# Group norm with patch top-k: another order of the work on GpSimd and ScalarE

## The diff under test

Each engine's set of operations is the same. Two differences of a tile stand ahead of the scatter on GpSimd and the gather stands last; on ScalarE the tile begins with two centred sums, the four slots stand closer to the middle, and the third difference's sum comes after the last slot. `ORDER_FIRST`, for image 0, is also another order.

```diff
-ORDER_FIRST = "p0 a0 v0 a1 p1 a2 v1 a3 a4 p2 v2 a5 a6 v3 a7 v4".split()
-ORDER = "p0 a0 v0 a1 p1 a2 o0 v1 a3 a4 o1 p2 v2 a5 o2 a6 v3 o3 a7 v4".split()
+ORDER_FIRST = "a0 a1 p0 v0 a2 a3 p1 v1 a4 a5 v2 p2 a6 v3 a7 v4".split()
+ORDER = "a0 a1 p0 v0 a2 a3 a4 v1 p1 a5 o0 v2 o1 a6 o2 v3 o3 p2 a7 v4".split()
@@ GpSimd, for each tile
                 n = tile - TILES
-                if n >= 2:
-                    scatter_block(n - 2)
                 wait_loaded(pool, tile)
                 if t == 0 and image:
                     pool.wait_ge(by_band_ready, 2 * image)
                     for k in range(len(placed(tile)) // 2):
                         difference(tile, k)
                     columns_at_edge(tile)
+                    if n >= 2:
+                        scatter_block(n - 2)
                     for k in range(len(placed(tile)) // 2, len(placed(tile))):
                         difference(tile, k)
                     gather_block(n)
                 elif t == LAST:
-                    if n >= 0:
-                        gather_block(n)
                     difference(tile, 0)
                     partition_spread(image)
                     difference(tile, 1)
@@
                     scales(image)
                     difference(tile, 2)
                     columns_at_edge(tile)
-                else:
+                    if n >= 2:
+                        scatter_block(n - 2)
                     if n >= 0:
                         gather_block(n)
+                else:
                     difference(tile, 0)
+                    difference(tile, 1)
                     end_columns(tile)
-                    difference(tile, 1)
+                    if n >= 2:
+                        scatter_block(n - 2)
                     columns_at_edge(tile)
                     difference(tile, 2)
+                    if n >= 0:
+                        gather_block(n)
```

## What the kernel has to compute

```python
def reference(x):
    v = _gn(x)                        # group norm, 32 groups of 8 channels, eps 1e-5
    # score of v: 0.5 * (|horizontal gradient| + |vertical gradient|) + 0.5 * |v|
    ex = conv(v, [-1, 0, 1])          # along the width, zero padding
    ey = conv(v, [-1, 0, 1]^T)        # along the height, zero padding
    s = 0.5 * (abs(ex) + abs(ey)) + 0.5 * abs(v)
    # mean of each 32 x 32 patch; for each of the 64 patch places of an image
    # the 128 channels with the largest means are kept
    sp = s.reshape(n, 256, 8, 32, 8, 32).mean(axis=(3, 5)).reshape(n, 256, 64)
    ranks = argsort(argsort(-sp, axis=1), axis=1)
    mask = ranks < 128
    return x + v * mask               # the mask spread over its patch
```

## The kernel as it stood

| | before |
|---|---|
| time, median of 2 runs | 2411.02 us (2410.64 to 2411.4) |
| profiled execution: its own time | 2417.53 us |
| profiled execution: its span | 2416.4 us |
| VectorE busy | 1695.0 us (70%) |
| ScalarE busy | 1446.0 us (60%) |
| TensorE busy | 1427.4 us (59%) |
| GpSimd busy | 1279.3 us (53%) |
| GpSimd idle ahead of the scatter (L372), waiting for ScalarE's slots (L623) | 601.5 us |
| ScalarE idle ahead of the sum of a difference (L653), waiting for GpSimd (L320) | 590.1 us |
| moved by DMA | 777.02 MB, mean 322 GB/s |

### Its profile

How to read it: one execution, slowest core, us unless ns; L and a number is a source line. 1 busy time by engine, 2 the same in 40 slices (tenths; PEclk the granted TensorE clock), 3 DMA queues, 4 the chain that set the end, 5 groups by cost and what they waited for, 6 DMA issues and landing times.

```text
span 2416.4 us, 15502 instructions
## 1 busy us (share of the span) xinstructions
PE 1427.4 (59%) x3503; PEld 692.3 (29%) x3503; DVE 1695.0 (70%) x3133; ACT 1446.0 (60%) x2377; POOL 1279.3 (53%) x1052
## 2 busy tenths in 40 slices
PE   6777776776666666076676666555766766650000
PEld 3333333433233323033332223232333323220000
DVE  8999999896767777079776767649876867649000
ACT  5656666666666766276566666758666676571243
POOL 5434333554664556176555664466665555554376
PEclk9888888878888888578888888877888888875555
DMA  9999997688999998809989999736768996325987
GB/s 399 395 402 404 402 420 289 278 324 358 374 360 364 361 376 338 344 36 411 391 353 374 372 363 360 281 152 269 307 270 355 366 367 269 131 89 221 368 299 268
DMA packets 94556, 777.02 MB, mean 322 GB/s; under 512 B 17656, under 2 KB 17656, under 8 KB 76032
## 3 DMA queue, kind: packets, MB, share of 16 engines
q1 hardware_dynamic: 20736, 536.88, 54.9%
q0 software_dynamic: 73728, 239.17, 25.8%
HBM read 427.82 MB, written 402.65 MB: 344 GB/s over the span
## 4 chain that ended last, share of the span: by engine, by line
ACT 32%; DVE 21%; POOL 19%; issue 19%; DMA 4%; PE 3%; POOLq 1%; DVEq 1%; another core or an unknown queue 0%; SPq 0%; ACTq 0%
ACT thrown L666 14%; POOL slots L357 10%; ACT slots L623 9%; DVE larger L719 7%; ACT vertical L659 7%; DVE stats L697 6%; POOL place L320 5%; POOL out_dram L372 4%; ACT place L653 3%; DMA slots<-in_x_dram,rows 2%; DVE scratch L834 1%; DVE sums L746 1%; DVE largest L832 1%; PE vertical L537 1%; DVE scratch L835 1%
## 5 line engine op out<-in xcount | busy, mean ns | idle before, releaser
L537 PE MATMUL vertical<-ring,plus 128*128 128x512 f32 (+1 forms) x1280 | 732.3, 657 | 428.6 <-ACT vertical L659 428.2
L539 PE MATMUL vertical<-ring,minus 128*128 128x512 f32 (+1 forms) x1280 | 684.5, 619 | 0.0
L719 DVE SCALAR_TENSOR_TENSOR larger<-ring 128x960 bf16<-128x960 f32 x488 | 651.1, 1371 | 20.3
L697 DVE BATCH_NORM_STATS2 stats<-ring 128x6 f32<-128x512 f32 x1024 | 625.2, 679 | 12.9 <-DMA ring<-in_x_dram 9.4
L372 POOL DMA_INDIRECT out_dram<-slots,rows x256 | 260.5, 1018 | 669.8 <-ACT slots L623 601.5
L666 ACT ACTIVATE thrown<-ring,record 128x1024 bf16<-128x1024 f32 x512 | 583.2, 1139 | 3.1 <-DVE record L708 0.6
L653 ACT ACTIVATE place<-place 128x960 f32<-128x960 f32 x216 | 214.8, 994 | 590.1 <-POOL place L320 590.1
L537 PEld LDWEIGHTS vertical<-ring,plus 128*128 128x128 f32 x1280 | 258.9, 218 | 730.0 <-ACT vertical L659 421.7
L320 POOL TENSOR_TENSOR place<-ring 128x960 f32<-128x960 f32 x192 | 433.9, 2262 | 39.8 <-ACT place L653 17.3
L659 ACT ACTIVATE vertical<-vertical 128x960 f32<-128x960 f32 x320 | 304.8, 952 | 187.2 <-PE vertical L539 186.5
L623 ACT ACTIVATE slots<-slots,offset,factor 128x1024 f32<-128x1024 f32 x256 | 309.9, 1230 | 163.3 <-DMA slots<-in_x_dram,rows 145.2
(11 more groups left out here) (102 smaller groups left out, 1019.9 us busy)
## 6 DMA issues: line engine op xcount, KB each, us to landing
ring<-in_x_dram SPq DMA_DIRECT2D x63, 4096.0 KB, 14.9
out_dram<-ring SPq DMA_DIRECT2D x51, 4096.0 KB, 26.1
out_dram<-ring SPq DMA_DIRECT2D x14, 2048.0 KB, 12.2
out_dram<-in_x_dram SPq DMA_DIRECT2D x12, 2048.0 KB, 55.6
ring<-in_x_dram SPq DMA_DIRECT2D x4, 1024.0 KB, 7.9
slots<-in_x_dram,rows POOLq DMA_INDIRECT x256
out_dram<-slots,rows POOLq DMA_INDIRECT x256
```

Of the source, the lines that this page charges most:

```text
L537: nc.tensor.matmul(v[:, first:end], plus[:], xs[:, first + 2 * PATCH:end + 2 * PATCH], start=True, stop=False)
L539: done = nc.tensor.matmul(v[:, first:end], minus[:], xs[:, first:end], start=False, stop=True)
L697: nc.vector.bn_stats(stats[:, k, :], buffer[:, k * BN:(k + 1) * BN])
L719: nc.vector.scalar_tensor_tensor(out=larger[w % 2][:].rearrange("p (r c) -> p r c", r=PATCH), in0=xs[:, w, :, 2:], scalar=0.0, in1=xs[:, w ...
```

## Measured

The kernel now needs 7.1% less time.

The changed kernel takes 2240.76 us (2238.43 to 2243.1), against 2411.02 us: the ratio is 0.9294 with a 95% interval of 0.9252 to 0.9336, so it is faster by about 7%. The profiled execution took 2243.1 us at a span of 2241.9 us.

The account below looks back on a forecast made before the run. The prediction took one chain through GpSimd and ScalarE to bound images 1 to 3, with DMA or VectorE as next limit. Terms of 75 and 65 us gave about 140 us off 2411: 2272 us, range 2205 to 2340.

Parts of the forecast that it names:

- DMA's images 1 and 2: Tiles of images 1 and 2: DMA becomes the limit, 35 us shrink to about 31, about 75 us over some 28 tiles.
- VectorE's image 3: Tiles of image 3: VectorE and ScalarE limit at about 28 us, some 11 tiles at 6 us, 65 us.
- the rankings: The rankings of the images: they stay as they are, with no gain counted.
- The chain in ordinary tiles: Images 1 to 3: scatters, gathers and first difference run in series with ScalarE, 35.1 us a tile; the change removes scatters and gathers.
- strongest way to the other side: Later gathers in a fuller DMA: ScalarE waits 14 us at its first slot, not 12 at the difference; about 2505 us.
- The end: The last 256 us of the kernel, gathers and scatters alone: they stay as they are.

## Afterwards

### Why the time fell within the forecast range, and which steps of the forecast missed

The forecast was 2272 us (2205 to 2340); measured were 2240.76 us against 2411.02. The direction held, and the gain came out 30 us larger, but the sum was right only in total, and that was luck: its two terms, DMA's images 1 and 2 and VectorE's image 3, were each about twice too large, and the largest part of the gain was in a step that it had set to nothing without a row to show it.

**Main cause: the step ahead of each ranking.** The forecast left the rankings as they were. In fact 115.4 of the 174.2 us gained up to VectorE's last record of image 3 came from the three steps in which an image's last tile begins: 92.5, 66.2 and 56.8 us became 38.7, 34.9 and 26.5 us. There GpSimd prepares the variance that VectorE waits for. Before, it first waited for ScalarE's slots, issued four scatters and four gathers, made a difference, and then stood at its own drain instruction for 39.74, 12.58 and 3.34 us; VectorE waited 59.4, 31.1 and 24.3 us in all. The change puts that block's scatter and gather behind the ranking's inputs; VectorE then waited 9.6, 5.7 and 3.2 us, and the drain lasted 9.31, 5.39 and 2.77 us. Moving them in the last tile alone, with all else as before, brought 2320.24 us (ratio 0.962, 0.958 to 0.9659), with ordinary tiles still at 33.7 to 34.1 us. Replacing only the drains by semaphore waits, in the kernel before, removed the gaps and brought 2354.76 us (ratio 0.977, 0.973 to 0.981), so the drain is shown to be part of it. The page before has a row that points there: VectorE sat idle 114.8 us ahead of the variance's step (L812), which runs only four times, and the 17th of the 40 slices has a granted clock of 0.5. The images were not alike either: from last record to last record images 1, 2 and 3 took 593, 564 and 552 us before, not 525 to 550 us each, and the rows behind the forecast are nearly all of ordinary tiles.

**The chain in ordinary tiles: real, but shortened by ScalarE's order and not by GpSimd's.** The forecast said that scatter, gather and first difference stand in series with ScalarE's slots, at 35.1 us a tile, and that two early differences on GpSimd, with centred sums at the start of ScalarE's list, would take them off that chain. (The 35.1 us is one slow interval; the ordinary tiles took 33.7 us.) The chain was real: with ScalarE's new orders alone, in which three more of ScalarE's own steps stand between the last slot and the next difference, the tiles took 30.6 to 31.4 us and the kernel 2300.57 us (ratio 0.9535, 0.9489 to 0.9581). GpSimd's new order did not do it where DMA is nearly full: alone, it took the chain's waits away, but ScalarE waited for late gathers in their place, and images 1 and 2 stayed at 33.9 us (image 3 fell to 31.2 us). And with GpSimd's old order put back in all but the last tile of an image, the changed kernel took 2236.09 us, a ratio of 0.9268 (0.9239 to 0.9297) that overlaps 0.9294 (0.9252 to 0.9336) of the change as it is. So on balance the gain of the ordinary tiles comes from ScalarE's order: GpSimd's moves there cost about 1 us a tile in images 0 to 2 and gave 1.6 us back in image 3 (29.4 against 31.0 us).

**Images 1 and 2: DMA at about 31 us, half of the gain forecast.** The forecast had 75 us for these two images; outside the steps named above they gave 37.8 us (22.8 and 15.0), at 32.2 and 32.0 us a tile. In each, the first full tile behind the ranking lost 7 to 9 us, for a reason that was not followed. What held them is the mechanism that the forecast named as its strongest way to the other side, in a milder form: gathers that leave last meet a full DMA, and ScalarE waits about 20 us at its first slot in every other tile, so that tiles alternate between 25.4 and 38 to 40 us with DMA at 0.94 busy. With the gather in its old, earlier place there was no such alternation, DMA reached 0.98, and tiles took 31.3 us. Leaving out half of each plain store in these images made the alternation go away, at 29.2 and 29.8 us a tile and 2177.67 us in one run. So the alternation comes from late gathers that meet DMA's load; that is shown, and the two orders of GpSimd differ by about 1 us a tile here. That DMA alone would hold the tiles at about 31 us, as forecast, fits the 0.98 but isn't shown: the chain's waits of 9.5 and 9.8 us stood in the same stretch, and the stores were not shortened in that order.

**Image 3: VectorE at about 28 us, the mechanism right, the size off.** The forecast had 65 us from 11 tiles; the tiles outside the last step gave 36.7 us. The limit is VectorE as forecast, busy 256.67 of 263.2 us, but at 29.4 us a tile, and the first three tiles lost 9.5 us in all (22.2, 26.0 and 33.7 us became 31.4, 25.4 and 34.6). VectorE's own work got longer: the operation that reads two shifted views of a patch took this much before (first row, 1791.7 to 2061.4 us, 64 patches of two instructions each) and after (second row, 1688.8 to 1952.0 us, 72 patches):

```profile
core 0: us, DVE busy (x), PEclk, DMA share, GB/s
1791.70:2061.40 269.70, 83.28 (x128) 0.85 0.84 334
```

```profile
1688.80:1952.00 263.20, 123.41 (x144) 0.85 0.86 351
```

That is 1.30 us a patch before and 1.71 us after, 3.3 us more for a tile of eight. Over the whole kernel the mean of the instruction rose from 1371 to 1629 ns, at the same count of 488.

What makes it longer is GpSimd's work at the same moment. An operation of the changed kernel that started beside a difference of GpSimd, in image 3, and the one that ran right behind it:

```profile
1809.78 2.23 POOL L320 TENSOR_TENSOR place<-ring 128x960 f32<-128x960 f32 x1
1810.06 2.97 DVE L723 SCALAR_TENSOR_TENSOR larger<-ring 128x960 bf16<-128x960 f32 x1
1812.96 1.15 DVE L723 SCALAR_TENSOR_TENSOR larger<-ring 128x960 bf16<-128x960 f32 x1
```

In ten tiles of image 3 (the 5th to the 14th) 57 of 80 such operations of the changed kernel ran clear of GpSimd's elementwise operations, at 1.15 us in the mean, and 23 overlapped one, at 3.17 us. Before the change it was 70 at 1.16 us and 10 at 2.58 us. The Trainium skill, page "SBUF — State Buffer", section "SBUF: two separate sides", says that a VectorE operation with two SBUF inputs and a GpSimd operation that reads SBUF exclude each other for a whole instruction, whichever comes first. This trace agrees on VectorE's side: the operation with two inputs grew by 19% in the mean as more of its executions overlapped GpSimd's, while VectorE's statistics, with one input, stayed at 679 and 677 ns. GpSimd's own wait hardly shows, as its differences took 2262 and 2256 ns in the mean.

**Image 0: not in the forecast.** It lost 15.7 us, tiles going from 27.4 to 28.4 us. (The forecast read about 29 us a tile there; it was 27.4.) VectorE is the limit both before, busy 321.28 of 329.40 us, and after, 332.91 of 341.00 us, and the same operation got longer, overlapping GpSimd's elementwise operations in 37 of 89 executions (the 4th to the 14th tile) where it had been 15 of 89. Over 12 tiles before (first row) and after (second row), columns as above:

```profile
82.80:412.20 329.40, 130.79 (x194) 0.88 0.98 396
```

```profile
85.70:426.70 341.00, 153.23 (x194) 0.86 0.94 376
```

That is 1.9 us more a tile, of which other operations of VectorE gave back about 0.9 us. Neither engine's order alone does it: GpSimd's alone gave 26.6 us a tile, ScalarE's alone 27.3 us.

**The end: right.** From the last ranking's rows to the end of the kernel it is 218 us before and after; the forecast had left that part as it was.

Told by edits and not by place, the gain has two main parts, and they do not add: GpSimd's new branch for an image's last tile alone is worth 3.8%, ScalarE's orders alone 4.65%, and both together, without the other moves of GpSimd, 7.3%. One overlap is seen in the tiles: ScalarE's orders alone already shorten the step ahead of the third ranking from 56.8 to 30.8 us.

### What to carry to other kernels

Look first for single long waits around a kernel's turning points: three steps out of 64 tiles held two thirds of this gain, and a mean over ordinary tiles doesn't show them. A row of the page with a small count and a large idle time is where they show. Before small dependent steps on GpSimd that another engine waits for, issue no scatters or gathers, or order the steps by semaphores in place of a drain: the drain took up to 39.74 us behind them, and with a semaphore the gap was under 0.1 us. When a chain runs through two engines, move independent work of the waiting engine into its wait, as ScalarE's order does here, and don't buy a shorter chain with later gathers where DMA is nearly full.

### What the runs showed of the hardware

In the kernel before, GpSimd's drain behind scatters and gathers lasted 39.74 us while DMA was busy, with three 4 MB stores of SyncE's queue issued just ahead; it lasted 12.58 us and 3.34 us in the later images, and 0.14 us in image 0, where no scatter or gather had been issued. In images 1 and 2 it ended as DMA fell idle (0.80 of the last 12 us and 0.62 of the last 6 us, then 0.00); in image 3 DMA was idle in its second half. But a busy DMA isn't all of it: with the last tile's branch moved alone, the drain lasted 9.31 us in image 1, the first half with DMA at 0.01, and 2.77 us in image 2 with DMA at 0.00. What the drain waits for was not tried.

During the wait of 39.74 us TensorE had no work, and its granted clock stood at 0.50, the lower of its two levels (1.2 GHz); it was at 0.74 in the 12 us after the wait, while TensorE was busy 11.13 us of them, and at 1.00 in the 10 us after those.
